# The first pair's attention operands in a buffer of the whole program, filled in the block before, and seven fills ahead of the weight loads

### Which function is being tuned?

```python
x = x + tanh(g_xattn[0]) * gated_long_convolution(ctx, ctx, layernorm(x), ...)   # block 1
x = x + tanh(g_ffn[0]) * moe(layernorm(x), ...)          # block 2: shared expert + top 2 of 8
x = x + tanh(g_xattn[1]) * xattn(layernorm(x), ctx, mask, mask, ...)             # block 3
x = x + tanh(g_ffn[1]) * ffn(layernorm(x), ...)          # block 4: 4 experts by token index

# xattn: 16 heads of 16 channels, 512 positions
q = Wq @ target + bq; k = Wk @ source + bk; v = Wv @ source + bv
dot = mask * (q.T @ k) / sqrt(16) - (1 - mask) * 1e6
out = (softmax(dot) * mask) @ v
```

### What does the change do?

A tile `slot0` of 128 x 2 x 512 is allocated for the whole program. In the experts' block its two halves hold the low parts of the second element's keys, until they are spilled. SyncE then waits for the mask rows, for the spilled keys of the second element, and for the first halves of the first element's keys and queries, and issues fill 0 into `slot0`. It does so ahead of the last two stores of x to HBM (`rows2`). In the attention block `slot0` is slot 0 of eight, and fills 1 to 7 are all issued ahead of the first weight loads and of the second element's first query spill. In the last layer `slot0` holds one hidden state's high and low parts, which had tiles of their own.

```diff
@@ program
+        m["slot0"] = keep("slot0", [P, 2, L], F32R)        # and a semaphore fill0_in that crosses the barrier
@@ spill: the caller now gives hi and lo of one j
+def fill_half(eng, lay, rows, b, h, landed):
+    eng.dma_start(rows.bitcast(F32), bass.AP(tensor=lay.tensor, offset=(b * 2 * QROWS * AH + h) * L,
+                                             ap=[[AH * L, QROWS], [QROWS * AH * L, 2], [1, L]])).then_inc(landed, 16)
@@ moe_phase
-        k_hi = sb("k_hi", [P, BC * KC, L], F32R); k_lo = sb("k_lo", [P, BC * KC, L], F32R)
+        k_hi = sb("k_hi", [P, BC * KC, L], F32R); p_lo = sb("k_lo", [P, KC, L], F32R)
+        k_lo = [p_lo[:, j, :] for j in range(KC)] + [m["slot0"][:, j, :] for j in range(KC)]
@@ moe_phase, sync, in the loop over t, after the store of x at t == KC - 1
                 if t == KC - 1:
                     for j in range(KC):
                         sp.wait_ge(phi_ok, j + 1)
                         spill(...)
                         sp.wait_ge(plo_ok, j + 1)
                         spill(...)
+                    sp.wait_ge(s["mlay_out"], 16 * 2 * 2 * BC)
+                    for side in range(2):
+                        sp.wait_ge(s["lay_out"][0, side, 0], 16 * 3)
+                    for j in range(KC):
+                        sp.wait_ge(s["lay_out"][BC - 1, 1, j], 16 * 3)
+                    for n in range(2):
+                        fill_half(sp, lay, m["slot0"][n * P // 2:n * P // 2 + QROWS], 0, n, s["fill0_in"])
@@ attention_phase
-            qk = sb("qk", [P, SLOTS, 2, L], F32R)
+            qk = sb("qk", [P, SLOTS - 1, 2, L], F32R)
-        fill_in = [sem(f"fill_in{i}") for i in range(SLOTS)]
+        fill_in = [s["fill0_in"]] + [sem(f"fill_in{i}") for i in range(1, SLOTS)]
-        operand = lambda u, j, side: qk[j * P // 2:j * P // 2 + QROWS, u % SLOTS, side]
+        slot = lambda u: qk[:, u % SLOTS - 1] if u % SLOTS else m["slot0"]
+        operand = lambda u, j, side: slot(u)[j * P // 2:j * P // 2 + QROWS, side]
@@ attention_phase, sync
             sp.wait_ge(s["mlay_out"], 16 * 2 * 2 * BC)
-            for u in range(SLOTS // 2):
+            for u in range(1, SLOTS):
                 fill(sp, u)
             sp.wait_ge(vpiece_ok, 2)
             for n in range(AHEAD):
                 load(n)
...
             spill_second(0)
-            for u in range(SLOTS // 2, SLOTS):
-                fill(sp, u)
@@ ffn_phase
-    ... h_hi = sb("h_hi", [P, LB, P], F32R); h_lo = sb("h_lo", [P, LB, P], F32R)
+    ... h_hi, h_lo = (m["slot0"][:, i, :].rearrange("p (k w) -> p k w", k=LB) for i in range(2))
```

More of the change, by code:

```diff
@@ L79, in program @@
              "bqk": keep("bqk", [P, 4]), "lowest": keep("lowest", [P, 1]), "first": keep("first", [P, 1])}
-        s = {n: sem(n, True) for n in ("ident_ok", "mhalf_ok", "tanh_ok", "mb_in", "bqk_in", "mrow_out", "mlay_out", "wlo_ok", "clo_ok", "out_done")}
+        s = {n: sem(n, True) for n in ("ident_ok", "mhalf_ok", "tanh_ok", "mb_in", "bqk_in", "mrow_out", "mlay_out", "wlo_ok", "clo_ok", "out_done", "fill0_in")}
+        m["slot0"] = keep("slot0", [P, 2, L], F32R)
         s["rows2_out"] = [sem(f"rows2_out{b}", True) for b in range(BC)]
@@ L112, in spill @@
         sp.dma_start(bass.AP(tensor=lay.tensor, offset=(((b * 2 + o) * QROWS + HI + row * HD) * AH + j * AH // KC) * L,
-                             ap=[[AH * L, HD], [L, AH // KC], [1, L]]), part[:, b * KC + j, :].bitcast(F32)).then_inc(s["lay_out"][b, o, j], 16)
+                             ap=[[AH * L, HD], [L, AH // KC], [1, L]]), part.bitcast(F32)).then_inc(s["lay_out"][b, o, j], 16)
+def fill_half(eng, lay, rows, b, h, landed):
+    eng.dma_start(rows.bitcast(F32), bass.AP(tensor=lay.tensor, offset=(b * 2 * QROWS * AH + h) * L,
+                                             ap=[[AH * L, QROWS], [QROWS * AH * L, 2], [1, L]])).then_inc(landed, 16)
 def project_queries(pe, bank, m, z_hi, z_lo, j, products=range(3 * KC)):
@@ L677, in moe_phase @@
         last_gates = lambda a: a.rearrange("p k f -> p (k f)")[:, 0:TILES * L].rearrange("p (t l) -> p t l", t=TILES)
-        projm, p_hi, p_lo = last_gates(gu_raw[:]), k_hi, k_lo
+        projm, p_hi = last_gates(gu_raw[:]), k_hi
         m["q"], m["q_hi"], m["q_lo"] = projm, last_gates(gu_hi[(MU - 1) % 2][:]), last_gates(gu_lo[(MU - 1) % 2][:])
@@ L696, in _ @@
                     sp.wait_ge(klo_ok, KC * b + j + 1)
-                    spill(sp, lay, s, k_hi, k_lo, b, 1, j)
+                    spill(sp, lay, s, k_hi[:, b * KC + j, :], k_lo[b * KC + j], b, 1, j)
             def weights(u):
@@ L736, in _ @@
                         sp.wait_ge(phi_ok, j + 1)
-                        spill(sp, lay, s, p_hi, p_lo, 0, 0, j, (0, 2))
+                        spill(sp, lay, s, p_hi[:, j, :], p_lo[:, j, :], 0, 0, j, (0, 2))
                         sp.wait_ge(plo_ok, j + 1)
-                        spill(sp, lay, s, p_hi, p_lo, 0, 0, j, (1,))
+                        spill(sp, lay, s, p_hi[:, j, :], p_lo[:, j, :], 0, 0, j, (1,))
+                    sp.wait_ge(s["mlay_out"], 16 * 2 * 2 * BC)
[5 more added lines that the diff above has]
+                        fill_half(sp, lay, m["slot0"][n * P // 2:n * P // 2 + QROWS], 0, n, s["fill0_in"])
         @block.gpsimd
@@ L754, in _ @@
                     pool.wait_ge(khi_ok, i)
-                    pool.tensor_tensor(k_lo[:, i - 1, :], kraw[:, i - 1, :], k_hi[:, i - 1, :], ALU.subtract).then_inc(klo_ok, 1)
+                    pool.tensor_tensor(k_lo[i - 1], kraw[:, i - 1, :], k_hi[:, i - 1, :], ALU.subtract).then_inc(klo_ok, 1)
             for j in range(FC, CHUNKS):
@@ L1130, in attention_phase @@
         block = both.enter_context(nc.Block())
-        operand = lambda u, j, side: qk[j * P // 2:j * P // 2 + QROWS, u % SLOTS, side]
-        maxrow = lambda u, j: qk[j * P // 2 + MAX:j * P // 2 + MAX + MAXROWS, u % SLOTS, 0]
+        slot = lambda u: qk[:, u % SLOTS - 1] if u % SLOTS else m["slot0"]
+        operand = lambda u, j, side: slot(u)[j * P // 2:j * P // 2 + QROWS, side]
+        maxrow = lambda u, j: slot(u)[j * P // 2 + MAX:j * P // 2 + MAX + MAXROWS, 0]
         def fill(eng, u):
@@ L1142, in fill @@
             for n in range(2):
-                eng.dma_start(operand(u, n, slice(0, 2)).bitcast(F32),
-                              bass.AP(tensor=lay.tensor, offset=(b * 2 * QROWS * AH + 2 * pair + n) * L,
-                                      ap=[[AH * L, QROWS], [QROWS * AH * L, 2], [1, L]])).then_inc(fill_in[u % SLOTS], 16)
+                fill_half(eng, lay, operand(u, n, slice(0, 2)), b, 2 * pair + n, fill_in[u % SLOTS])
         @block.sync
@@ L1172, in spill_second @@
                 sp.wait_ge(qlo_ok, j + 1)
-                spill(sp, lay, s, m["q_hi"], m["q_lo"], 1, 0, j)
+                spill(sp, lay, s, m["q_hi"][:, KC + j, :], m["q_lo"][:, KC + j, :], 1, 0, j)
             spill_second(0)
-            for u in range(SLOTS // 2, SLOTS):
-                fill(sp, u)
             for b in range(BC):
@@ L1545, in ffn_phase @@
     zhi = sb("zhi", [P, FE, LB, P], F32R); zlo = sb("zlo", [P, FE, LB, P], F32R)
-    act_g = sb("act_g", [P, L]); hid = sb("hid", [P, L]); h_hi = sb("h_hi", [P, LB, P], F32R); h_lo = sb("h_lo", [P, LB, P], F32R)
-    h_hi, h_lo = (h_hi[:], zhi[:, 0]), (h_lo[:], zlo[:, 0])
+    act_g = sb("act_g", [P, L]); hid = sb("hid", [P, L]); h_hi, h_lo = (m["slot0"][:, i, :].rearrange("p (k w) -> p k w", k=LB) for i in range(2))
+    h_hi, h_lo = (h_hi, zhi[:, 0]), (h_lo, zlo[:, 0])
     psG = [ps(f"psG{i}") for i in range(2)]; psU = [ps(f"psU{i}") for i in range(2)]
```

### Where does the old version spend its time?

How to read it: one execution, slowest core, us unless ns; L and a number is a source line. 1 busy time by engine, 2 the same in 40 slices (tenths; PEclk the granted TensorE clock), 3 DMA queues, 4 the chain that set the end, 5 groups by cost and what they waited for, 6 DMA issues and landing times. The chain is left out here.

```text
span 410.0 us, 5654 instructions; the slowest of 8 cores (402.4 to 410.0 us)
## 1 busy us (share of the span) xinstructions
PE 361.1 (88%) x1842; PEld 256.9 (63%) x1842; DVE 264.7 (65%) x472; ACT 176.1 (43%) x324; POOL 186.7 (46%) x191
## 2 busy tenths in 40 slices
PE   0889998989899999999999569799899989779796
PEld 0779897868788788889898444333333332457584
DVE  3477678777533474564165329778888984789472
ACT  1351220544433350525023306778787777535070
POOL 2557867529102131221020426648988543338531
PEclk9999999999999999999999867579999999869899
DMA  6799995043975538521014392879776411446031
GB/s 146 158 242 267 219 236 203 2 157 95 314 206 138 149 119 239 160 76 70 2 51 141 101 258 107 210 214 233 203 197 145 117 42 48 115 197 205 2 153 51
DMA packets 28449, 61.38 MB, mean 150 GB/s; under 512 B 5238, under 2 KB 5366, under 8 KB 27648
## 3 DMA queue, kind: packets, MB, share of 16 engines
q1 hardware_dynamic: 26260, 56.07, 49.0%
q10 hardware_dynamic: 2160, 4.96, 4.1%
HBM read 51.76 MB, written 9.61 MB: 150 GB/s over the span
## 5 line engine op out<-in xcount | busy, mean ns | idle before, releaser
L1508 DVE TENSOR_REDUCE att_nmax<-att_psS 128x1 f32<-128x512 f32 x128 | 79.6, 681 | 21.3 <-PE att_psS L1438 21.3
L1372 ACT ACTIVATE att_pt<-att_psB 128x512 f32<-128x512 f32 x128 | 69.6, 602 | 22.9 <-PE att_psB L1449 14.8
L1438 PE MATMUL att_psS<-att_qk 56*128 56x512 f32 x128 | 55.1, 517 | 12.8 <-DMA att_qk<-att_lay 7.6
L764 POOL TENSOR_TENSOR moe_hid<-moe_hid,cwb 128x512 f32<-128x512 f32 (+1 forms) x15 | 19.5, 1306 | 80.0 <-DVE moe_hid L1030 56.0
L1449 PE MATMUL att_psB<-att_qk 56*128 56x512 f32 x128 | 54.3, 510 | 1.5 <-ACT att_pt L1372 1.5
L1438 PEld LDWEIGHTS att_psS<-att_qk 56*128 56x128 f32 x128 | 24.0, 209 | 50.3 <-DVE att_nmax L1508 28.4
L412 PE MATMUL mix_psY<-mix_kv,mix_skew 128*128 128x288 f32 (+3 forms) x256 | 46.9, 340 | 2.7 <-DVE mix_z L541 1.5
L1262 POOL TENSOR_TENSOR att_qk<-att_mrow,ident 4x512 fp32r<-4x512 f32 x32 | 33.0, 1031 | 31.9 <-ACT att_mrow L1329 30.7
L412 PEld LDWEIGHTS mix_psY<-mix_kv,mix_skew 128*128 128x128 f32 x256 | 42.7, 200 | 7.7 <-issue 2.2
L1030 DVE TENSOR_TENSOR moe_hid<-moe_psU,moe_act_g 128x512 f32<-128x512 f32 (+1 forms) x18 | 10.7, 599 | 35.5 <-issue 19.7
L831 ACT ACTIVATE moe_act_g<-moe_psG 128x512 f32<-128x512 f32 (+1 forms) x18 | 9.4, 526 | 55.8 <-PE moe_psG L858 55.8
(11 more groups left out here) (314 smaller groups left out, 865.4 us busy)
## 6 DMA issues: line engine op xcount, KB each, us to landing
mix_skew<-taps_pad SPq DMA_DIRECT2D x28, 256.0 KB, 12.0
att_qk<-att_lay SPq DMA_DIRECT2D x32, 224.0 KB
gu_raw<-in_moe_gu SPq DMA_DIRECT2D x4, 1536.0 KB, 9.1
ffn_gu_raw<-in_ffn_gu SPq DMA_DIRECT2D x16, 256.0 KB, 8.0
ffn_gu_raw<-in_ffn_gu SPq DMA_DIRECT2D x8, 512.0 KB, 7.0
moe_dn_raw<-in_moe_dn SPq DMA_DIRECT2D x4, 768.0 KB, 9.4
att_lay<-moe_k_hi SPq DMA_DIRECT2D x12, 256.0 KB, 7.6
cwb<-cw_rows SPq DMA_DIRECT2D x12, 256.0 KB
```

The costliest lines, as they stand in the source:

```text
L764: pool.tensor_tensor(hid[:, j % 2, part], hid[:, j % 2, part], cwb[:, u % 2, c, cols], ALU.mult).then_inc(hid2_ok, 1)
L1372: act.activation(pt[:, e % PTS, k, 1 - j, :], psB[(8 * e + i) % 3][:], ACT.Exp).then_inc(exp_ok, 1)
L1438: pe.matmul(psS[n % 3][:], operand(u, j, 0)[:, cols], operand(u, j, 1), start=True, stop=True).then_inc(s_ok, 1)
L1508: dve.tensor_reduce(nmax[:, u % 2, j * P // 2 + k:j * P // 2 + k + 1], psS[n % 3][:], AX.X, ALU.max, negate=True).then_inc(max_ok, 1)
```

### How fast was the old version?

| | before |
|---|---|
| time, median of 3 runs | 412.19 us (411.95 to 412.96) |
| time of the profiled execution | 411.75 us |
| span of its slowest core (core 3) | 410.0 us |
| spans of the eight cores | 402.4 to 410.0 us |
| TensorE busy in the span | 361.1 us (88%) |
| VectorE busy | 264.7 us (65%) |
| granted clock, mean of core 3 | 0.946 |
| TensorE in attention waiting for an operand fill | 7.6 us |

### Did it help?

Faster: a run takes 0.84% less time than it did.

| | before | after |
|---|---|---|
| time, median of 4 runs | 412.1 us (411.95 to 412.96) | 408.89 us (408.42 to 409.38) |
| ratio, with its 95% interval | 1 | 0.9916 (0.989 to 0.9942) |
| time of the profiled execution | 411.75 us | 409.38 us |
| spans of the eight cores | 402.4 to 410.0 us | 398.6 to 407.7 us |
| slowest core of the profile | core 3 | core 5 |

The kernel is 3.2 us faster, and 5.8 us were forecast. The change ran again on a second chip, at 408.71 us beside 415.0 us for the kernel before, with a ratio of 0.9847 (0.9808 to 0.9887). There it gained 6.3 us. The gain is real, and its size differed between the two chips. In some launches the cores of one die run at a lower clock and take 3% to 9% longer; the times given for a kernel are medians of its other launches.

A forecast was written before the change was run, and what follows sets the result against it. It took later work to hang on TensorE and VectorE: 4.4 (fill 0) + 2.5 (unit 4) - 0.5 (barrier) = 6.4 us, or 405.8; half a microsecond off for the clock gave 406.3 us, range 402.8 to 409.8.

The forecast's parts named there:

- The wait for fill 0: After the barrier, TensorE stands still 5.00 us for fill 0; issued earlier, the query projection starts 4.4 us earlier.
- The barrier: End of the experts' block: issuing fill 0 ahead of the last two stores moves the barrier by 0 to 1 us.
- The rival in which the stores hold the barrier for 3 us: Query spill lands late, barrier held 3 us, 10 us more of full units at low clock: about 413.5 us; slower 0.06.
- The wait of unit 4: At unit 4, VectorE's maxima stand still 2.46 us because fills 4 to 7 come late; earlier issue gains 2.5 us.
- The clock: If full clock returns at a fixed distance from the experts' block, units with output products run longer at 1.2 GHz: 0.5 us off.
- The shift is kept to the end: All later work hangs on TensorE and VectorE and should keep the shift, though first weight loads come some 5 us later.

### Why was the prediction right in its direction and too large in size?

The main cause of the 3.2 us is the first pair's fill, issued before the barrier. With that fill alone, and the other fills left in their old order, the kernel ran at 0.9877 and 0.9891 of the kernel before on two chips. Its last row maximum came at 99.8 and 100.5 us after the barrier, where the whole change has 100.3 and 100.4 and the kernel before 104.3. With the new order of the fills alone it ran at 0.9983 (0.9946 to 1.0019) and had 104.7 us.

- **The wait for fill 0 (forecast 4.4 us): right.** The forecast was that the query projection would no longer be held by fill 0 but by the low parts of the normalised rows. The trace after shows that very wait (2.65 us, ended by GpSimd's `zlo`) and VectorE's first maximum of unit 1 at 13.1 us after the barrier on the median core, 17.8 before: 4.8 us before rounding.
- **The barrier (forecast 0.5 us of loss, up to 1): slightly too dark.** SyncE held the stores of x until the query spill had landed, 4.8 us, but the last tile of x was not ready before that. From its last addition to the first instruction after the barrier it takes 2.27 to 2.32 us on every core, before and after. The rival in which the stores hold the barrier for 3 us did not come about. The landing itself had to be awaited: the Trainium skill, "DMA: Bandwidth & Descriptors", section "Two DMAs through the same engine are not ordered", says that a DMA that reads what an earlier one wrote has to be issued after that one's completion semaphore. No run here tried it without.
- **The wait of unit 4 (forecast 2.5 us): the step that failed.** It was read as 2.46 us from the slowest core of one profile. On the mean of the eight cores of that profile the wait was 0.7 us, and core 7, whose span was only 1.6 us shorter than the slowest, had none. Taking away a wait that only one core has lets the next core end the launch. And what there was of it was given back: unit 3 fell from 5.8 to 5.1 us and unit 4 rose from 7.4 to 8.3, as TensorE did the first output products at 1.2 GHz. With only the order of the fills changed, the wait was gone on all eight cores, units 3 and 4 together took 13.2 us as before, and the time stayed at 0.9983.
- **The clock (forecast 0.5 us of loss): right in direction, too small, and not by the condition named.** The forecast took off 0.5 us in case the full clock came back at a fixed distance from the end of the experts' block. It did not: on the median core it came back 35.2 us after the barrier, 37.9 before. But unit 4 began 5.1 us earlier, so it still had more of its time at 1.2 GHz, 6.6 us in place of 4.5 on the mean of the cores. Of the 5.1 us gained up to unit 4 on the median core, 1.0 us was gone at unit 5. On core 2 TensorE's records leave no gap in that unit, at a granted clock of 0.50. With the scores of units 1 to 3 computed twice the full clock came back before unit 4, which then took 5.4 us instead of 8.3, and the last maximum came 1.8 us earlier in spite of 24 more products. So a run shows what the low clock costs in unit 4. The Trainium skill, "TensorE: Matmul & The Clock Gate", section "What's actually happening", says that the gate follows "how busy the PE has been recently"; by that rule more products in units 1 to 3 bring the full clock sooner, and this run agrees. The busy time of the profile's records does not follow that rule by itself, as core 2 shows with 14.50 us without a gap at 0.50.
- **The shift is kept to the end: right.** From unit 5 on nothing more was lost (from its first maximum to the last 63.5 us in both), nor from the last maximum to the end (73.2 us on the median core in both). The first weight loads were issued 9.5 us after the barrier on the median core in place of 5.4, and nothing of that is seen here.

4.8 us from fill 0 and 0.3 us from unit 4's wait on the median core, less 1.0 us in unit 4, make the 4.0 us at the last maximum. The launches do not show just that. On the first chip they gained 3.2 us. In the one profile of each the median core reached the barrier 1.5 us later after the change. Nothing shows that the change did this, as with the experts' block of before and only the new order of the fills it was as late (230.5 us). In the same profile the core that ended last, core 5, had also dropped to 1.2 GHz during its query projection (granted clock 0.65 between 235.7 and 242.5 us, where core 2 had 1.00), and needed 15.6 us to unit 1 instead of 13.1. On the second chip the same kernel gained 6.3 us, more than the 5.8 us forecast. No trace of the kernel before is kept from there, so where the 2.3 us beyond the trace's 4.0 come from stays open. That this gain is near the forecast is luck, since a term of 2.5 us in it did not come about.

What stays open: whether the new order of the fills is worth anything in the time of the launch. On one chip the change had a median 0.7 us below that of fill 0 alone, 408.71 and 409.43 us, with overlapping intervals; the profiles of the two agree to 0.1 us at the last maximum of the median core.

### What carries over to other kernels?

A wait that the profile shows on the slowest core alone is worth, in the time of all eight, no more than the distance to the next core that lacks it: here 1.6 us for a wait of 2.46 us. Read the same row on the next slowest cores before it goes into the sum. A transfer whose inputs are ready before a barrier can be issued before it, into a buffer that lives on both sides; here that gave 4.8 us in the trace for two issues of 0.4 us each. Before work is pulled forward, look at the granted clock of the stretch it moves into: here unit 4 started 5.1 us earlier and ended only 4.1 us earlier, as it did more of its work at half the clock.

### What did the hardware show that was not expected?

- TensorE's records can be busy without a gap and the clock still stay low: 5.00 of 5.00 us and 9.50 of 9.50 us at a granted clock of 0.50 on core 2 of the changed kernel. The ends of products are modelled in the profile, so this is the busy time of the records. Eight extra score products in each of units 1 to 3 brought the full clock before unit 4.
- Products of 512 columns on all rows started 0.43 us apart in core 5's query projection at 1.2 GHz. The Trainium skill, "TensorE: Matmul & The Clock Gate", section "Wait — 56ns, not 53.3ns?", gives 426.7 ns from start to start for back-to-back products of 512 columns at the low clock; the trace agrees.
- A short stall can be followed by a larger loss. On core 6 of a profile with fill 0 alone VectorE waited 1.81 us for a small DMA, its next instruction of 128 x 16 elements took 1.60 us where core 5 took 0.18, and TensorE stood idle for 2.97 us. Then the granted clock was 0.54 over 15 us. Units 7 to 9 together took 8.4 us more than on most cores, and this core ended last, with a span of 411.7 us. Why the small instruction took so long was not tested.
